# Top-2 mixture of experts after cross-attention: eight fixed regions of slots, weights stationary, results added in memory by DMA

**Trace summary.** The page is one execution under the profiler, slowest core; times in us unless marked ns, Lnnn a source line. Parts: engine busy times, 40 slices in busy tenths (PEclk is TensorE's granted clock), DMA queues, the critical chain, the costliest instruction groups (busy, mean ns, idle before and its releaser), DMA issues.

```text
span 399.9 us, 8048 instructions
## 1 busy us (share of the span) xinstructions
PE 344.5 (86%) x2423; PEld 259.0 (65%) x2424; DVE 267.1 (67%) x702; ACT 161.6 (40%) x333; POOL 51.3 (13%) x67
## 2 busy tenths in 40 slices
PE   3379999999999999969158999999999999999910
PEld 2277777777777777647035666777767777677610
DVE  4858889898988988846826555555555665555516
ACT  2337777777777777665002112211112212211210
POOL 5000000000000000000030111112212211112200
PEclk9779999999999999997559999999999999999965
DMA  6535544444444441017000101000010010000137
GB/s 213 192 121 175 157 140 136 147 139 142 138 141 138 139 143 28 16 34 298 0 26 5 37 27 29 26 28 26 28 39 26 26 39 26 26 26 26 26 88 258
DMA packets 19483, 34.73 MB, mean 87 GB/s; under 512 B 3616, under 2 KB 13856, under 8 KB 19456
## 3 DMA queue, kind: packets, MB, share of 16 engines
q1 hardware_dynamic: 17584, 29.28, 23.3%
q0 software_dynamic: 1872, 5.11, 4.3%
HBM read 25.59 MB, written 4.59 MB: 75 GB/s over the span
## 4 chain that ended last, share of the span: by engine, by line
PE 77%; DMA 8%; DVE 6%; issue 4%; SPq 2%; ACT 2%; POOL 0%; DVEq 0%; POOLq 0%; ACTq 0%
PE bank L1062 12%; PE ps_qk L1079 11%; PE ps_st L1062 9%; PE bank L882 8%; PE ps_x L898 8%; PE ps_st L891 8%; DMA work_a<-xn_dram,gidx 4%; PE ps_qk L934 4%; PE ps_qk L935 3%; PE ps_st L1071 3%; PE ps_x L1002 2%; PE ps_x L952 2%; PE ps_x L1040 2%; PE ps_x L1052 1%; DMA kz<-ks 1%
## 5 line engine op out<-in xcount | busy, mean ns | idle before, releaser
L614 DVE TENSOR_REDUCE mraw<-bank 128x2 f32<-128x512 f32 x128 | 84.5, 677 | 6.9 <-PE bank L882 6.1
L882 PE MATMUL bank<-kz,qs 128*128 128x256 f32 x256 | 59.1, 326 | 8.8 <-DMA kz<-ks 6.1
L484 ACT ACTIVATE work_a<-ps_st 128x1024 f32<-128x1024 f32 x64 | 62.9, 1023 | 4.3 <-PE ps_st L891 4.3
L1079 PE MATMUL ps_qk<-w_sb,work_a 128*128 (+1 forms) x228 | 56.8, 386 | 1.3 <-issue 0.8
L1062 PE MATMUL bank<-w_sb,work_a 128*128 x152 | 55.2, 488 | 2.6 <-DVE work_a L806 2.1
L882 PEld LDWEIGHTS bank<-kz,qs 128*128 128x128 f32 x256 | 40.5, 193 | 17.4 <-issue 4.2
L1062 PE MATMUL ps_st<-w_sb,work_a 128*128 x152 | 48.1, 458 | 0.0
L773 DVE TENSOR_TENSOR work_b<-cst,pos 128x2048 bf16<-128x2048 f32 x21 | 48.0, 2285 | 0.0
L526 ACT ACTIVATE work_a<-bank 128x352 f32<-128x352 f32 x19 | 8.8, 463 | 91.1 <-PE bank L1062 91.1
L1079 PEld LDWEIGHTS ps_qk<-w_sb,work_a 128*128 128x128 f32 (+1 forms) x228 | 40.4, 190 | 8.1 <-issue 3.7
L891 PE MATMUL ps_st<-q,kz 128*128 128x256 f32 x256 | 38.2, 292 | 0.0
(11 more groups left out here) (129 smaller groups left out, 450.4 us busy)
## 6 DMA issues: line engine op xcount, KB each, us to landing
w_sb<-in_wts SPq DMA_DIRECT2D x28, 544.0 KB, 3.8
kz<-ks SPq DMA_DIRECT2D x128, 32.0 KB, 1.9
w_sb<-in_wts SPq DMA_DIRECT2D x1, 2176.0 KB, 9.5
work_a<-y_dram SPq DMA_DIRECT2D x8, 256.0 KB, 5.2
xn_dram<-cx_sb SPq DMA_DIRECT2D x8, 128.0 KB, 4.1
out<-x_sb SPq DMA_DIRECT2D x8, 128.0 KB, 2.1
x_sb<-in_xin SPq DMA_DIRECT2D x1, 896.0 KB, 7.4
cx_sb<-in_ctx SPq DMA_DIRECT2D x1, 896.0 KB, 6.0
```

The source lines that it names most:

```text
L484: nc.scalar.activation(es[:, c % 2, 2 * pair:2 * pair + 2, :, :].rearrange("p h k q -> p (h k q)"), ps_st[:, 2 * pair:2 * pair + 2, :].rea ...
L614: V.tensor_reduce(mraw[:, v % 2, h, :], turn_bank(v, h)[:].rearrange("p (k f) -> p k f", k=2), AX, ALU.max).then_inc(S["max_done"], 1)
L882: ins = mm(turn_bank(v, h)[:, qc * L:(qc + 1) * L], lhsT=qs[:, v % 4, qc * P:(qc + 1) * P], rhs=kz[:, v % 4, h, :], start=True, stop=True)
L1079: ins = mm(ps_y, lhsT=hT[0:FB[k], j % 2, k, :], rhs=w_sb[0:FB[k], bass.ds(e * EW + UPW + ((j % 2) * 3 + k) * L, L)], start=(j % 2 == 0 and ...
```

**Timings so far.**

- time, median of 3 runs: 401.16 us (399.99 to 401.57)
- profiled execution, its own time: 401.72 us
- its span in the profile: 399.9 us
- TensorE matmul busy: 344.5 us (86%)
- VectorE, ScalarE, GpSimd busy: 67%, 40%, 13%
- mean granted TensorE clock: 0.937 of full

**Task.**

```python
def _L0_ffn_ref(x, gate_w, w1, w2, w3):          # 1024 tokens, D = 256, 8 experts, H = 704
    scores = xt @ gate_w.T
    top_w, top_idx = jax.lax.top_k(scores, 2)
    top_w = jax.nn.softmax(top_w, axis=-1)
    combine = zeros((T, E)).at[arange(T)[:, None], top_idx].add(top_w)
    for e in range(E):
        h = jax.nn.silu(xt @ w1[e].T) * (xt @ w3[e].T)
        y = y + combine[:, e:e + 1] * (h @ w2[e].T)
    return y
x = x + tanh(g_xattn[0]) * _L0_xattn_ref(_layernorm(x), ctx_2048, ...)
x = x + tanh(g_ffn[0]) * _L0_ffn_ref(_layernorm(x), gate_w, w1, w2, w3)
```

**Patch.**

- Each expert has a region of 1152 slots in memory, four rounds of 288. A token's slot is its rank within the expert plus the region's start. Its normalized row is scattered to its two slots by indirect DMA, and so is a pair (token number, weight). Empty slots of the first round hold zero rows and point to spare rows of the accumulator.
- The experts are served in turn with static addresses: 288 rows each are loaded, turned, and moved past the weights, which are now stationary, in blocks of 128 columns of H (704 = 5 x 128 + 64; the block of 64 holds w1 and w3 side by side). h comes out turned as the down product needs it; y has to be turned back.
- y is scaled by the weight on its way out of PSUM and added by an indirect DMA with an add to acc_dram, which holds x1 since attention. One DMA copies acc_dram to the output at the end.
- Six of the eight token tiles are normalized (on GpSimd), turned and routed during the last steps of attention, the last two behind it.
- Only if an expert has more than 288 rows are three more rounds of all eight experts run.

Before each wait below, `arrive(eng, name, each, n, extra)` waits until the semaphore has reached each * n + extra (nothing at zero).

```diff
-RING = 4
-UPW = 2 * 2 * 2 * FH
-DNW = 2 * 3 * L
+FBLOCKS = 6
+FTAIL = F - 5 * P
+CAP = 288
+ROUNDS = 4
...
+            def load_rows(n, at):
+                arrive(sp, "xT_done", 1, n)
+                sp.dma_start(xg[:, 0:2, :], xs_dram[at(0, 2 * P)].rearrange("(m p) d -> p m d", p=P)).then_inc(S["xg_in"], 16)
+                sp.dma_start(xg[0:CAP - 2 * P, 2, :], xs_dram[at(2 * P, CAP - 2 * P)]).then_inc(S["xg_in"], 16)
+            def load_codes(n, at):
+                arrive(sp, "added", 48, n)
+                sp.dma_start(cg[:, 0:2, :], code_dram[at(0, 2 * P)].rearrange("(m p) c -> p m c", p=P)).then_inc(S["cg_in"], 16)
+                sp.dma_start(cg[0:CAP - 2 * P, 2, :], code_dram[at(2 * P, CAP - 2 * P)]).then_inc(S["cg_in"], 16)
...
+            sp.wait_ge(S["rows_out"], 16 * TOPK * NT)
+            sp.wait_ge(S["pv_done"], NU)
+            load_rows(0, main_rows(0))
+            sp.wait_ge(S["codes_out"], 16 * TOPK * NT)
+            load_codes(0, main_rows(0))
+            for e in range(1, E):
+                load_rows(e, main_rows(e))
+                load_codes(e, main_rows(e))
...
+            sp.wait_ge(S["added"], 48 * E)
+            sp.dma_start(out, acc_dram[0:TOK, :]).then_inc(S["out_done"], 16)
...
+                    pool.wait_ge(S["x1_done"], NT)
+                nc.gpsimd.dma_start(acc_dram[t * P:(t + 1) * P, :], x1).then_inc(S["acc_in"], 16)
...
+            def send_rows(t):
+                for j in range(TOPK):
+                    nc.gpsimd.indirect_dma_start(
+                        out=xs_dram, out_offset=bass.IndirectOffsetOnAxis(ap=pos[:, t, j:j + 1], axis=0),
+                        in_=cx_sb[:, t * L:(t + 1) * L], in_offset=None).then_inc(S["rows_out"], 16)
+            def send_codes(t):
+                for j in range(TOPK):
+                    nc.gpsimd.indirect_dma_start(
+                        out=code_dram, out_offset=bass.IndirectOffsetOnAxis(ap=pos[:, t, j:j + 1], axis=0),
+                        in_=cw[:, t, j, :], in_offset=None).then_inc(S["codes_out"], 16)
...
+            pool.wait_ge(S["rows_clear"], 16 * E)
+            for n, tiles in enumerate(BATCH):
+                pool.wait_ge(S["pos_done"], n + 1)
+                if n == 1:
+                    pool.wait_ge(S["xn2_done"], NT)
+                for t in tiles:
+                    send_rows(t)
+            finish_tile(NT - 1)
+            pool.wait_ge(S["slots_in"], 32)
+            pool.wait_ge(S["code_ready"], 2)
+            for t in range(NT):
+                send_codes(t)
+            def add_rows(n):
+                arrive(pool, "cg_in", 32, n, 32)
+                if not isinstance(n, int):
+                    pool.sem_inc(S["rest_turn"], 1)
+                for m, (at, many) in enumerate(SLOTS):
+                    arrive(pool, "ys_done", 3, n, m + 1)
+                    if not isinstance(n, int):
+                        pool.sem_inc(S["rest_turn"], 1)
+                    pool.wait_ge(S["acc_in"], 16 * NT)
+                    nc.gpsimd.indirect_dma_start(
+                        out=acc_dram, out_offset=bass.IndirectOffsetOnAxis(ap=cg[0:many, m, 0:1], axis=0),
+                        in_=ys[0:many, m, :], in_offset=None, compute_op=ALU.add).then_inc(S["added"], 16)
+            for e in range(E):
+                arrive(pool, "added", 48, e)
+                add_rows(e)
...
+            def up_block(n, b):
+                arrive(act, "up_done", FBLOCKS, n, b + 1)
+                arrive(act, "hid_done", FBLOCKS, n, b - 1)
+                if b == 0:
+                    nc.scalar.activation(sil[P - FTAIL:P, b % 2, :], up_psum(b, 0)[0:FTAIL, :],
+                                         ACT.Silu).then_inc(S["sil_done"], 1)
+                else:
+                    nc.scalar.activation(sil[:, b % 2, :], up_psum(b, 0), ACT.Silu).then_inc(S["sil_done"], 1)
+            def expert(n):
+                for b in range(FBLOCKS):
+                    up_block(n, b)
+                arrive(act, "y_done", 1, n)
+                for l in range(2):
+                    arrive(act, "dn_done", 2, n, l + 1)
+                    nc.scalar.copy(yT[:, l, :], ps_yk[l][:, 0:CAP]).then_inc(S["yTs_done"], 1)
+            for e in range(E):
...
+            def place(n):
+                a, b = BATCH[n][0], BATCH[n][-1] + 1
+                tiles = slice(a, b)
+                dve.wait_ge(S["rank_done"], n + 1)
+                link(V.tensor_tensor(rank[:, tiles, :], ps_rank[n][:, 0:b - a, :],
+                                     c_of("regions").unsqueeze(1).broadcast_to([P, b - a, E]), ALU.add))
+                link(V.tensor_tensor(prod[:, tiles], pick[:, tiles],
+                                     rank[:, tiles, :].unsqueeze(2).broadcast_to([P, b - a, TOPK, E]), ALU.mult))
+                link(V.tensor_reduce(posf[:, tiles, :], prod[:, tiles], AX, ALU.add))
+                V.tensor_copy(pos[:, tiles, :], posf[:, tiles, :]).then_inc(S["pos_done"], 1)
...
+            def all_steps(p, c):
+                step(p, c)
+                if c == NU:
+                    choose(0)
+                if c == NU + 1:
+                    place(0)
+            unit_steps(dve, all_steps)
+            dve.wait_ge(S["x1_kept"], NT)
+            dve.wait_ge(S["x2_aggr"], NT)
+            V.tensor_scalar(std1[:, NT - 2:], mv2[:, NT - 2:, 1], EPS, None, ALU.add).then_inc(S["xn_eps"], 1)
+            deviations(4, NT - 2, NT)
+            layernorm_out(NT - 2)
+            layernorm_out(NT - 1)
+            choose(1)
+            place(1)
...
+            def move_xT(n):
+                arrive(dve, "xT_done", 1, n, 1)
+                arrive(dve, "up_done", FBLOCKS, n)
+                for k in range(2):
+                    ins = V.tensor_copy(xT[:, k, :], ps_xk[k][:, 0:CAP])
+                ins.then_inc(S["xTs_done"], 1)
+            def up_block(n, b):
+                rows = slice(P - FTAIL, P) if b == 0 else slice(0, P)
+                arrive(dve, "sil_done", FBLOCKS, n, b + 1)
+                arrive(dve, "dn_done", 2, n)
+                V.tensor_tensor(hid[rows, b, :], sil[rows, b % 2, :], up_psum(b, b > 0)[rows, :],
+                                ALU.mult).then_inc(S["hid_done"], 1)
+            def move_y(n):
+                arrive(dve, "y_done", 1, n, 1)
+                arrive(dve, "cg_in", 32, n, 32)
+                arrive(dve, "added", 48, n)
+                for m, (at, many) in enumerate(SLOTS):
+                    V.tensor_scalar(ys[0:many, m, :], ps_y(m)[0:many, :], cg[0:many, m, 1:2].bitcast(F32), None,
+                                    ALU.mult).then_inc(S["ys_done"], 1)
+            move_xT(0)
+            for e in range(E):
+                for b in range(FBLOCKS):
+                    up_block(e, b)
+                    if b == 1 and e >= 1:
+                        move_y(e - 1)
+                if e + 1 < E:
+                    move_xT(e + 1)
+            move_y(E - 1)
...
+            def turned_early(c, late):
+                t = 2 * (c - 29) + late
+                if t == 0:
+                    pe.wait_ge(S["stacks_done"], NU)
+                if 1 <= t <= NT - 2:
+                    logits(t - 1)
+                if t < NT - 2:
+                    turn_x(t)
...
+            def turn_rows(n, evacuated):
+                arrive(pe, "xg_in", 32, n, 32)
+                arrive(pe, "ys_done", 3, evacuated)
                 for k in range(2):
-                    ins = nc.tensor.transpose(ps_xT[:, k, :], xg[:, r, k * P:(k + 1) * P], ident)
+                    for m, (at, many) in enumerate(SLOTS):
+                        ins = nc.tensor.transpose(ps_xk[k][:, at:at + many], xg[0:many, m, k * P:(k + 1) * P],
+                                                  ident[0:many, 0:many])
                 ins.then_inc(S["xT_done"], 1)
...
+            def up(n, b, w_at):
+                if b == 0:
+                    arrive(pe, "xTs_done", 1, n, 1)
+                arrive(pe, "hid_done", FBLOCKS, n, b - 1)
+                for w in range(1 if b == 0 else 2):
+                    block_at = 0 if b == 0 else 2 * b - 1 + w
                     for k in range(2):
-                        ins = mm(up_psum(h, w), lhsT=xT[:, c % 2, k, :],
-                                 rhs=w_sb[:, bass.ds(e * EW + ((k * 2 + h) * 2 + w) * FH, FH)],
+                        ins = mm(up_psum(b, w), lhsT=w_sb[:, w_at((k * 11 + block_at) * P, P)], rhs=xT[:, k, :],
                                  start=(k == 0), stop=(k == 1))
                 ins.then_inc(S["up_done"], 1)
...
+            def down(n, w_at):
+                for l in range(2):
+                    arrive(pe, "yTs_done", 2, n, l - 1)
+                    for k in range(FBLOCKS):
+                        if l == 0:
+                            arrive(pe, "hid_done", FBLOCKS, n, k + 1)
+                        ins = mm(ps_yk[l][:, 0:CAP], lhsT=w_sb[:, w_at(UPW + k * L + l * P, P)], rhs=hid[:, k, :],
```

(256 more changed lines are left out.)

412 lines of the change are left out of this document (135 added, 277 removed).

**After the run.** The edit cost 9.0% of the run time.

| | before | changed |
|---|---|---|
| time, median of four runs | 400.58 us | 436.81 us (435.01 to 437.13) |
| ratio | | 1.0899 (95%: 1.085 to 1.0949) |
| span in the profile | 399.9 us | 435.3 us |
| mean granted TensorE clock | 0.937 | 0.88 |
| first expert matmul | 205.3 us | 224.2 us |

The kernel became 9% slower, though TensorE is busy for a little less time (342.4 us against 344.5), and more of that time is at the lower clock. First, the page of the changed kernel: busy time; the span in 40 equal slices, each digit the busy share or the granted clock in tenths; and three groups of instructions (busy us, mean ns of one, idle us before them and what ended it).

A forecast was written before the change was run, and what follows sets the result against it. TensorE was taken to set the pace where the change acts, with a new chain of waits from SyncE's order: start 204 + expert work 142 + stalls 21 + end 18 = 385 us. It predicted 386 us, between 368 and 412.

The forecast's parts named there:

- the chain that makes the kernel slow: SyncE's order: rows of expert e+1 load behind the codes of e, which wait until e-1 has been added.
- until the first expert matmul: Start of the experts: stays near 204 us, with less index work.
- TensorE's own work on eight experts: Expert stage: 68 records of 288 columns plus 12 transposes, 17.8 us an expert, 142 us for eight.
- waits for rows inside the stage: TensorE wants rows at 11.3 us, they land near 14.3: 3 us for each of seven experts, 21 us.
- slower clock behind these waits: TensorE in the expert stage: no term in the sum; a falling clock appears only with stalls of 6 to 7 us.
- end: After the last product: turn and scale 1.5, adds 3, landing 3, copy some 6 us, and close; about 18 us.
- The add: Indirect adds of y: three an expert, 0.99 us of issue each and 2.5 us to landing, ending near 10 us.
- the strongest way to the other side: Accumulating scatter lands in 6 us, stalls become 6 to 7 us, TensorE's clock falls: about 412 us; slower overall 0.24.
- a scatter and a second load take the gather's place: Before the experts: these replace the gather while index work shrinks, so the start stays near 204 us.
- The work of an expert: TensorE per expert of 288 slots: products 16.5 us plus 12 transposes 1.3 us, 17.8 us.
- No expert had more than 288 rows: Rarer case: an expert holds over 288 rows, and three further rounds double the time.

**Why the prediction was wrong.**

The prediction said 386 us, between 368 and 412, and faster; measured were 436.8 us against 400.6, 9% slower. It named the chain that makes the kernel slow (the rows of the next expert are loaded behind codes that wait for the adds of the last), but sized what hangs on it too low and took the start as unchanged. By terms, in the traces:

| term | predicted | measured |
|---|---|---|
| until the first expert matmul | 204 us | 224.2 us |
| TensorE's own work on eight experts | 142 us | 147.1 us (with the rows loaded ahead) |
| waits for rows inside the stage | 21 us | 31.2 us |
| slower clock behind these waits | 0 | 17.7 us |
| end | 18 us | 15.1 us |
| sum | 385 us | 435.3 us |

So two steps failed: the price of the chain (waits and clock, 28 us too low together) and the start that was taken as unchanged (20 us too low). Against the kernel before, the traces show a start 18.9 us later, an expert stage of 196.0 instead of 172.7 us, and an end 6.8 us shorter.

**The main cause of the slowdown is the order of two loads on SyncE.** The rows of expert e+1 are issued behind the codes of expert e, and these wait until the y rows of e-1 have been added in memory. With nothing changed but that order (rows of e+1 issued ahead of the codes of e), the kernel took 386.4 us instead of 436.8, which is 3.7% below the kernel before (ratio 0.9634, 0.9593 to 0.9674); TensorE's waits for rows inside the stage went from 31.2 us to none, and the stage from 196.0 to 147.1 us. The late start stayed as it was in that kernel (225.1 us), so it alone does not make the change slower.

**The waits: right chain, too short.** The prediction let the rows land 14.3 us after an expert's first matmul, 3 us after TensorE wants them. The trace shows 4.1 to 4.3 us for experts 2 to 7 and 6.3 us for the first switch, which stood behind the queue of 16 scatters of codes on GpSimd until 237.9 us. In the round that starts at 303.03 us, TensorE wants the rows 11.3 us later, as forecast, and they land after 15.4 us. Two terms were mis-sized. The add was costed as a plain scatter at 0.99 us and takes 1.55 us of GpSimd with 0.30 us between two: from the first add to the landing of the last 6.5 us instead of 5.5. And the first add starts at 5.1 us, after the third scaling, instead of 4.3; what holds it back was not tested. The loads behind the adds took 0.4 us less than forecast. With a plain scatter in the add's place (0.96 us each, accumulation left out) the waits fell to 20.4 us in all and the time to 422.7 us. The add is a link of the chain, not its cause: with the rows loaded ahead, the plain scatter changes nothing that can be measured (384.9 against 386.4 us).

**The clock: left out of the likeliest case.** The prediction kept TensorE's slower clock for the strongest way to the other side, with stalls of 6 to 7 us. It comes with the short ones already. That rival was also added up wrongly: its longer stalls alone are 21 to 28 us more, and the clock by the prediction's own figures (4.72 against 2.37 us for eight records) another 16 us for seven experts, which gives 422 to 430 us and not 412, so the range ended too low. Behind each wait of 4 us six transposes take up to 1.79 us instead of 1.03 and the 12 down records of the first half up to 5.9 us instead of 3.0; in the switch at 243 us the granted clock reads like this (window, length, busy time of TensorE, weight loads, VectorE, ScalarE, GpSimd, clock, DMA share, GB/s):

```profile
240.00:244.00 4.00, 0.66 (x3) 0.34 (x3) 0.00 (x0) 0.00 (x0) 0.00 (x0) 0.72 0.30 74
244.00:248.00 4.00, 4.00 (x11) 2.78 (x11) 0.82 (x2) 0.00 (x0) 0.00 (x0) 0.50 0.00 0
248.00:250.00 2.00, 2.00 (x8) 1.49 (x7) 0.00 (x0) 0.00 (x0) 0.00 (x0) 0.85 0.00 0
250.00:264.00 14.00, 14.00 (x62) 10.84 (x60) 3.44 (x8) 2.85 (x7) 4.50 (x3) 1.00 0.18 21
```

TensorE is fully busy from 244 to 248 us and runs at the lower of its two levels, 1.2 instead of 2.4 GHz; from 250 us on it has the full clock again, until the next wait. The stage lost 196.0 - 147.1 = 48.9 us against the kernel with the rows loaded ahead; 31.2 us are waits, and the remaining 17.7 us are this: counted piece by piece, the transposes and the first half behind the seven waits took 17.0 us more than at full clock. With the plain scatter each wait but the first was 2.3 to 2.4 us, and the loss by the clock was as large, 16.8 us. The Trainium skill, in "TensorE: Matmul & The Clock Gate", section "HAM oscillation — how this bites in real kernels", describes the pattern: a wait for DMA in every round of a loop lets the clock fall, and the price is paid in every round. This trace agrees, at 17.0 / 7 = 2.4 us a round.

**The start: the largest single term.** The prediction said that a scatter and a second load take the gather's place, so that experts start as before. They start 18.9 us later (224.2 against 205.3), in two parts. First, attention ends later: the six early tiles' routing sits in its last steps, among attention's own instructions on TensorE and ScalarE; TensorE idles 3.5 us for the first tile that GpSimd has normalized (1.21 us a tile, 0.40 us on VectorE before) and then works at half clock (granted clock 0.51 from 170 to 175 us), and the last x1 comes at 197.0 instead of 184.3 us. With that routing moved one step later the clock there was full, x1 came at 192.8 us and the first expert's rows were turned 3.6 us sooner (434.4 us in all, a difference that the intervals do not separate). What makes up the other 8 us and more of the tail's delay was not isolated. Second, all sixteen scatters of rows are issued one behind the other at 1.27 us from 197.0 us on, because the positions of the early tiles are not there before 196.1 us, when the tail is nearly over; the last is through 12 us after the last positions. The prediction's start has one scatter in the gather's place, where the path has a queue of sixteen, 20 us long; no run changed this queue alone. The final routing, for two tiles instead of eight, was 2 us shorter (8.1 us from x1 to positions instead of 10.1).

**What held.** The work of an expert, 17.8 us, is 18.28 us where nothing interrupts it, most of the difference being the transposes of the rows at 1.03 us for six rather than 0.66. (The 147.1 us above also hold 2.4 us of slower clock in the first expert, behind the wait for its rows: its 44 up records took 13.1 us instead of 10.7.) The end was 15.1 us against 18. No expert had more than 288 rows: one round was served. That the change beats the kernel before was wrong as built, 36 us slower with the chain in it, and right with the rows loaded ahead, 14 us faster.

**What to carry to other kernels.**

When one in-order queue issues both the loads of the next round and loads that wait for the last round's results, the prefetch is only as early as the slowest thing ahead of it: write the issue order out, and put what depends on nothing first. Price a wait of TensorE in a loop by the wait and by the slower clock behind it; here 4.1 us of waiting cost 6.5 in a typical round, and a third less waiting left the loss by the clock as it was. Work moved into another stage's tail is not free because engines look idle there: ask whose instructions it stands among, and count every transfer that queues behind the last one needed.

**What the runs showed of the hardware that was not expected.**

- An indirect DMA with an add took 1.55 us of GpSimd for 128 rows of 1 KB, a plain one 0.96 us, and landed in 2.7 to 2.9 us as the last of three in the chain where the plain one took 2.1. The Trainium skill, "DMA: Bandwidth & Descriptors", section "Rules for kernel authors", says that an accumulating DMA reads its destination and writes it later, and that one has to wait for the earlier DMA on the same bytes; the kernel keeps the adds of two experts apart by such a wait. No run tried them without that wait.
- A scatter of 8-byte rows (the codes) cost GpSimd as much as one of 1 KB rows: 0.96 us each, and 0.30 us between two. Sixteen of them hold it for 20 us.
- With waits of 2.3 to 2.4 us (plain scatter) the clock came down behind five of six (first half of the down product in 4.9 to 5.7 us) and stayed full behind one (3.18 us).
- Normalizing a tile of 128 x 256 took GpSimd 1.21 us and VectorE 0.40 us.
